# Context first in the DMA queue, keys as TensorE's first work, and one reciprocal for a pair of heads, in a four-layer cross-attention on 8 cores

### What does this kernel compute?

```python
# x: 8 x 112 x 256, ctx_2048: 8 x 375 x 512; per core one of the 8
def big_layer(x, ctx, mask_A, mask_B, Wq, Wk, Wv, Wo, bo, idx_A, idx_B):
    q, k, v = x @ Wq, ctx @ Wk, ctx @ Wv            # 1024 wide, 16 heads of 64
    logits = einsum('bhqd,bhkd->bhqk', q, k) / 8
    col_bias = zeros((112, 375))
    col_bias[:, idx_A] = -20 * (1 - mask_A)[:, None]
    col_bias[:, idx_B] = -20 * (1 - mask_B)[:, None]
    probs = softmax(logits + col_bias)
    return merge_heads(probs @ v) @ Wo + bo + x
```

### Which lines change?

- The first transfer of the queue carries masks, token indices, context piece 0 and its keys weights; the other context pieces and values weights 0 follow, and only then the input and first queries weights. The two small transfers on ScalarE's queue are gone.
- The weights of unit 1 go ahead of the rest of the queries weights. The queries and output weights of layer 1 (and layer 2's) go behind units 4 and 5, the row data behind unit 4.
- The first three pieces (both keys of unit 0, first values product) are TensorE's first work after the warm-up; the queries follow. FILL and QUERY_SLOTS deal the other pieces anew, also in the later layers.
- One reciprocal per pair of heads, after both exponentials. In layer 0 the scaling goes from ScalarE and VectorE to VectorE and GpSimd.
- Context splits come first on ScalarE and VectorE. The one warm-up matmul (of two instructions) between queries and bias is gone.

```diff
-WARM_UP, WARM_UP_AGAIN = 5, 1
+WARM_UP = 5
...
 FILL = (
-    {"queries": "2120", "scores": "20000000", "transpose": "12111211", "attend": "10011010", "output": "01010011", "turn": "1"},
-    {"queries": "0110", "scores": "00000020", "transpose": "21000000", "attend": "21102010", "output": "01001000", "keys2": "0", "turn": "1"},
-    {"queries2": "10", "scores": "01112000", "transpose": "00001010", "attend": "00001000", "output": "0001", "turn": "1"},
-    {"queries": "0010", "scores": "00000000", "transpose": "10100000", "attend": "00100100", "output": "00010000"},
+    {"queries": "4010", "scores": "00000000", "transpose": "11111111", "attend": "11002101", "output": "01000001", "turn": "2"},
+    {"queries": "1010", "scores": "01130001", "transpose": "00200000", "attend": "01010010", "output": "01101000", "keys2": "0", "turn": "1"},
+    {"queries2": "10", "scores": "01111000", "transpose": "00011010", "attend": "00001000", "output": "0001", "turn": "1"},
+    {"queries": "0010", "scores": "00000001", "transpose": "10000000", "attend": "10100100", "output": "00000000"},
 )
+FIRST = 3
-QUERY_SLOTS = ((-1, -1, 0), (-1, 0, 1), (0,), (-1, 0, 2))
+QUERY_SLOTS = ((-1, 0, 0), (-1, 0, 2), (0,), (-1, 0, 3))
...
-NORM = (("act","dve"),("dve","pool"),("dve","pool"),("dve","dve"))
+NORM = (("dve","pool"),("dve","pool"),("dve","pool"),("dve","dve"))
...
+    steps.extend(fill[:FIRST])
+    del fill[:FIRST]
...
+            sp.dma_start(first_flat[:, 0:MASKS_TOKENS + TP + QW], io["first"]).then_inc(sems["dma_ctx0"], 16)
+            for c in range(1, CTC):
+                sp.dma_start(first[:, c], io["ctxT_wk"][c - 1]).then_inc(sems[f"dma_ctx{c}"], 16)
+            sp.dma_start(wv_raw[0][:], io["wv"][0]).then_inc(sems["dma_wv0"], 16)
             sp.dma_start(x_wq[:, 0, :, 0:S + first_quarter], io["xT_wq"]).then_inc(sems["dma_x_wq"], 16)
-            for c in range(CTC):
-                sp.dma_start(first[:, c], io["ctxT_wk"][c]).then_inc(sems[f"dma_ctx{c}"], 16)
-            sp.dma_start(wv_raw[0][:], io["wv"][0]).then_inc(sems["dma_wv0"], 16)
+            unit_weights(1)
             sp.dma_start(wq[:, 0, :, first_quarter:], io["wq"][0][:, :, first_quarter:]).then_inc(sems["dma_wq0"], 16)
-            unit_weights(1)
             sp.dma_start(wo[:, 0], io["wo"][0]).then_inc(sems["dma_wo0"], 16)
-            sp.dma_start(rows_in[:], io["rows"]).then_inc(sems["dma_rows"], 16)
             unit_weights(2)
             unit_weights(3)
             sp.dma_start(wk2_raw[:], io["wk2"]).then_inc(sems["dma_wk2"], 16)
+            unit_weights(4)
+            sp.dma_start(rows_in[:], io["rows"]).then_inc(sems["dma_rows"], 16)
+            unit_weights(5)
+            layer_weights(1)
             sp.dma_start(wq2[:], io["wq2"]).then_inc(sems["dma_wq2"], 16)
             sp.dma_start(wo2[:], io["wo2"]).then_inc(sems["dma_wo2"], 16)
-            layer_weights(1)
-            for u in range(4, 2 * QUARTERS):
-                unit_weights(u)
+            unit_weights(6)
+            unit_weights(7)
...
                     if step == ("queries", 0, 0):
-                        warm_up(WARM_UP_AGAIN)
                         token_bias()
...
             # ScalarE
+            split_context()
...
                     if step == ("queries", 0, 0):
                         token_bias(0)
-                        split_context()
+                    elif step == ("keys", 0, 1):
                         split_values_weights(0)
-                        token_bias(1)
-                        token_bias(2)
...
                     elif step == ("values", 0, 2):
                         split_values_weights(1)
+                        token_bias(1)
+                        token_bias(2)
...
             # VectorE
             def normalise(n):
+                dve.wait_ge(sems["act_exp"], 2 * n + 2)
+                nc.vector.reciprocal(row_inv[:, n % HELD], row_sum[:, n % HELD]).then_inc(sems["dve_inv"], 1)
                 for e in range(2):
-                    dve.wait_ge(sems["act_exp"], 2 * n + e + 1)
-                    nc.vector.reciprocal(row_inv[:, n % HELD, e:e + 1], row_sum[:, n % HELD, e:e + 1]).then_inc(sems["dve_inv"], 1)
...
             token_bias()
+            split_context()
```

More of the change, by code:

```diff
@@ L37 @@
 NOWHERE = T
+MASKS_TOKENS = S + 4
 KV_HEADS, HD2 = 4, 16
@@ L198, in split @@
             return [sb(name + "_hi", shape, F32R), sb(name + "_lo", shape, F32R)]
-        first = sb("first", [P, CTC, TP + QW])
+        first_flat = sb("first", [P, MASKS_TOKENS + CTC * (TP + QW)])
+        first = first_flat[:, MASKS_TOKENS:].rearrange("p (c w) -> p c w", c=CTC)
         ctx_raw, wk_first = first[:, :, 0:TP], first[:, :, TP:]
@@ L225, in program @@
         x_in, norm_w = rows_in[:, 0:C], rows_in[:, 4 * C:5 * C]
-        masks = sb("masks", [BIAS_ROWS, S])
+        masks = first_flat[0:BIAS_ROWS, 0:S]
         bo = [rows_in[:, (1 + i) * C:(2 + i) * C] for i in range(3)]
@@ L235, in program @@
         no_bias = sb("no_bias", [S, T])
-        tok_i = sb("tok_i", [BIAS_ROWS, 4], I32)
+        tok_i = first_flat[0:BIAS_ROWS, S:MASKS_TOKENS].bitcast(I32)
         tok = sb("tok", [BIAS_ROWS, 4])
@@ L257, in program @@
         BIAS_BANKS = (*ps_t, ps_pv)
-        names = """dma_masks dma_rows dma_ctx0 dma_ctx1 dma_ctx2 dma_ctx3 dma_x_wq dma_wk0 dma_wk1 dma_wv0 dma_wv1 dma_wq0 dma_wq1 dma_wo0 dma_wo1
+        names = """dma_rows dma_ctx0 dma_ctx1 dma_ctx2 dma_ctx3 dma_x_wq dma_wk0 dma_wk1 dma_wv0 dma_wv1 dma_wq0 dma_wq1 dma_wo0 dma_wo1
             dma_wk2 dma_wq2 dma_wo2 dma_out
@@ L635, in scale_probs @@
                     if NORM[n // PAIRS][e] == "act":
-                        act.wait_ge(sems["dve_inv"], 2 * n + e + 1)
+                        act.wait_ge(sems["dve_inv"], n + 1)
                         copy(probs[:, n % HELD, e, :], probs[:, n % HELD, e, :], row_inv[:, n % HELD, e:e + 1]).then_inc(sems["act_norm"], 1)
@@ L663, in token_bias @@
                 copy(neg_bias[i][:], BIAS_BANKS[i][0:S, 0:T]).then_inc(sems["act_bias"], 1)
-            act.dma_start(tok_i[:], io["tokens"]).then_inc(sems["dma_masks"], 16)
-            act.dma_start(masks[:], io["masks"]).then_inc(sems["dma_masks"], 16)
+            split_context()
             scored = None
@@ L771, in normalise @@
             def normalise(n):
+                dve.wait_ge(sems["act_exp"], 2 * n + 2)
+                nc.vector.reciprocal(row_inv[:, n % HELD], row_sum[:, n % HELD]).then_inc(sems["dve_inv"], 1)
                 for e in range(2):
-                    dve.wait_ge(sems["act_exp"], 2 * n + e + 1)
-                    nc.vector.reciprocal(row_inv[:, n % HELD, e:e + 1], row_sum[:, n % HELD, e:e + 1]).then_inc(sems["dve_inv"], 1)
                     if NORM[n // PAIRS][e] == "dve":
-                        dve.wait_ge(sems["dve_inv"], 2 * n + e + 1)
+                        dve.wait_ge(sems["dve_inv"], n + 1)
                         nc.vector.tensor_scalar(probs[:, n % HELD, e, :], probs[:, n % HELD, e, :], row_inv[:, n % HELD, e:e + 1], None,
@@ L839, in token_bias @@
             def token_bias():
-                dve.wait_ge(sems["dma_masks"], 32)
+                dve.wait_ge(sems["dma_ctx0"], 16)
                 dve.wait_ge(sems["pool_const"], 3)
-                step_done(nc.vector.tensor_copy(tok[:], tok_i[:]))
+                step_done(nc.vector.tensor_copy(tok[:], tok_i))
                 step_done(nc.vector.tensor_scalar(wrap[:], tok[:], 0.0, float(T), ALU.is_lt, ALU.mult))
@@ L852, in token_bias @@
                 nc.vector.tensor_scalar(one_hot, col, own, None, ALU.is_equal).then_inc(sems["dve_step"], 1)
-                nc.vector.tensor_scalar(gain_hi, masks[:], 1.0, SUPPRESS, ALU.subtract, ALU.mult).then_inc(sems["dve_step"], 1)
+                nc.vector.tensor_scalar(gain_hi, masks, 1.0, SUPPRESS, ALU.subtract, ALU.mult).then_inc(sems["dve_step"], 1)
                 steps[0] += 2
-                step_done(nc.vector.tensor_scalar(gain, masks[:], 1.0, SUPPRESS, ALU.subtract, ALU.mult))
+                step_done(nc.vector.tensor_scalar(gain, masks, 1.0, SUPPRESS, ALU.subtract, ALU.mult))
                 nc.vector.scalar_tensor_tensor(gain_parts, gain_hi.bitcast(F32), is_low[0:BIAS_ROWS], gain, ALU.mult, ALU.subtract).then_inc(sems["dve_bias"], 1)
             token_bias()
+            split_context()
             scored = None
@@ L873, in _ @@
                     piece(NUMBER[step])
-                    if step == ("queries", 0, 0):
-                        split_context()
+                    if step == ("keys", 0, 1):
                         split_first_weights()
@@ L915, in scale_probs @@
                     if NORM[n // PAIRS][e] == "pool":
-                        pool.wait_ge(sems["dve_inv"], 2 * n + e + 1)
+                        pool.wait_ge(sems["dve_inv"], n + 1)
                         nc.gpsimd.tensor_tensor(probs[:, n % HELD, e, :], probs[:, n % HELD, e, :],
@@ L932, in _ @@
                         values_weights(u)
```

(11 more changed lines are left out.)

### What does the profiler show before the change?

One profiled execution on the slowest core, in us unless ns is written; L12 is line 12 of the kernel. 1 busy time (PEld: TensorE's weight loads), 2 busy tenths in 40 slices (PEclk: granted clock), 3 DMA queues, 4 the chain that ended last, 5 costly groups with the idle time before them and its releaser, 6 DMA issues.

```text
span 225.7 us, 4287 instructions; the slowest of 8 cores (220.9 to 225.7 us)
## 1 busy us (share of the span) xinstructions
PE 213.1 (94%) x1493; PEld 189.6 (84%) x1493; DVE 151.6 (67%) x468; ACT 129.7 (57%) x331; POOL 83.0 (37%) x118
## 2 busy tenths in 40 slices
PE   4799999987999999999999998899999999999994
PEld 3549999876998999999888897879988888888892
DVE  0453478746757652865978786478898637988881
ACT  2263598734659332667647575557876624746650
POOL 2032749612075640166946652312857110000000
PEclk9999999997999999999999999999999999999999
DMA  5999979993020376002530322000000000000000
GB/s 78 285 289 319 285 187 283 308 342 107 3 94 0 97 286 270 4 0 93 170 111 1 96 93 93 0 4 0 0 3 0 1 3 0 1 3 0 3 0 20
DMA packets 8260, 22.20 MB, mean 98 GB/s; under 512 B 848, under 2 KB 3776, under 8 KB 7856
## 3 DMA queue, kind: packets, MB, share of 16 engines
q1 hardware_dynamic: 8016, 21.89, 31.4%
q10 hardware_dynamic: 224, 0.04, 0.1%
HBM read 21.82 MB, written 0.11 MB: 97 GB/s over the span
## 4 chain that ended last, share of the span: by engine, by line
PE 78%; DMA 12%; DVE 3%; issue 2%; SPq 2%; POOL 1%; ACT 1%
PE bank L378 43%; PE bank L512 10%; DMA wk_raw<-in_wk 6%; PE bank L497 6%; DMA x_wq<-in_wq 5%; PE bank L562 5%; PE bank L436 4%; PE bank L540 4%; PE bank L529 3%; PE bank L490 2%; POOL wk_lo L895 1%; SPq L347 1%; DVE probs L768 1%; PE bank L400 1%; ACT v L587 1%
## 5 line engine op out<-in xcount | busy, mean ns | idle before, releaser
L895 POOL TENSOR_TENSOR wv_lo<-wv_raw,wv_hi 128x256 fp32r<-128x256 f32 (+1 forms) x46 | 33.8, 764 | 26.6 <-ACT wv_hi L587 26.6
L895 POOL TENSOR_TENSOR wk_lo<-wk_raw,wk_hi 128x256 fp32r<-128x256 f32 (+1 forms) x45 | 33.0, 763 | 27.2 <-ACT wk_hi L587 27.2
L378 PE MATMUL bank<-wv_hi,ctxT_hi 128*125 128x256 f32 (+1 forms) x140 | 42.5, 304 | 0.1
L378 PE MATMUL bank<-wv_hi,ctxT_lo 128*125 128x256 f32 (+1 forms) x140 | 40.2, 287 | 0.0
L378 PE MATMUL bank<-wv_lo,ctxT_hi 128*125 128x256 f32 (+1 forms) x140 | 40.1, 287 | 0.0
L630 ACT ACTIVATE probs<-probs,neg_max 112x375 f32<-112x375 f32 x64 | 38.3, 607 | 0.3 <-DVE neg_max L768 0.3
L587 ACT ACTIVATE pT<-bank 125x336 fp32r<-125x336 f32 x64 | 25.4, 449 | 19.2 <-PE bank L512 18.9
L378 PE MATMUL bank<-ctxT_hi,wk_hi 128*128 128x376 f32 x92 | 32.5, 353 | 0.0
L725 DVE TENSOR_TENSOR v<-bank,v 125x256 fp32r<-125x256 f32 (+1 forms) x39 | 15.7, 408 | 23.2 <-ACT v L587 22.8
L378 PE MATMUL bank<-ctxT_lo,wk_hi 128*128 128x376 f32 x92 | 30.8, 335 | 0.0
L378 PE MATMUL bank<-ctxT_hi,wk_lo 128*128 128x376 f32 x92 | 30.7, 334 | 0.0
(11 more groups left out here) (94 smaller groups left out, 380.6 us busy)
## 6 DMA issues: line engine op xcount, KB each, us to landing
wv_raw<-in_wv SPq DMA_DIRECT2D x11, 512.0 KB, 4.6
wk_raw<-in_wk SPq DMA_DIRECT2D x11, 512.0 KB, 6.3
wo<-in_wo SPq DMA_DIRECT2D x3, 1024.0 KB, 15.4
x_wq<-in_wq SPq DMA_DIRECT2D x2, 1024.0 KB, 9.5
first<-in_ctxT_wk SPq DMA_DIRECT2D x4, 316.0 KB, 8.1
x_wq<-in_wq SPq DMA_DIRECT2D x1, 768.0 KB, 12.2
wv_raw<-in_wv_wide SPq DMA_DIRECT2D x1, 640.0 KB, 8.5
rows_in<-in_rows SPq DMA_DIRECT2D x1, 560.0 KB, 18.1
```

Of the source, the lines that this page charges most:

```text
L378: last = nc.tensor.matmul(dst, lhs(a, c), rhs(b, c), start=(i == 0), stop=(i == total - 1))
L895: return nc.gpsimd.tensor_tensor(dst, raw, hi.bitcast(F32), ALU.subtract)
```

### How long did it take before?

| | us |
|---|---|
| time, median of 3 runs (lowest, highest) | 225.65 (224.69, 226.02) |
| the profiled execution's own time | 227.49 |
| its span on the slowest core, 5 | 225.7 |
| spans of cores 0 to 7 | 223.1, 225.3, 224.0, 220.9, 223.0, 225.7, 223.2, 221.9 |
| mean granted clock of cores 0 to 7 | 1.000, 0.992, 1.000, 1.000, 0.998, 0.992, 1.000, 1.000 |
| TensorE busy | 213.1 (94%) |
| VectorE, ScalarE, GpSimd busy | 151.6, 129.7, 83.0 |
| one scaling of a head's probabilities on GpSimd (16 of them) | 0.812 |
| splits of weights on GpSimd, keys and values together (91 of them) | 66.8 |

### Faster or slower?

New time over old: 1.0267, so slower.

| | before | after |
|---|---|---|
| time, median of 4 runs each (lowest, highest) | 225.56 (224.69, 226.02) | 231.85 (230.26, 233.17) |
| ratio to before, 95% interval | | 1.0267 [1.0215, 1.0318] |
| the profiled execution's own time | 227.49 | 230.26 |
| its span, slowest core | 225.7 | 228.5 |
| TensorE, VectorE, ScalarE, GpSimd busy | 213.1, 151.6, 129.7, 83.0 | 213.6, 161.0, 126.1, 89.4 |

The change makes the kernel 2.7% slower, about 6 us, where 221.2 us was forecast. Ratios leave out executions in which the cores of one die ran over 1% longer than the other's at a lower granted clock. First the two stretches that the forecast was about. This is the timeline of the changed kernel, core 1, with the rows that answer to the earlier trace rows.

The account below looks back on a forecast made before the run. TensorE, busy 94% of the span, was taken to bound the kernel, so only its idle time and slow stretches could be won: 225.65 - 1.5 (opening) - 3 (stall near 50 us) = 221.1 us; predicted 221.2, range 218.3 to 224.3.

Parts of the forecast that it names:

- the two stretches that the forecast was about: The kernel's opening, forecast to gain 1.5 us, and the stall near 50 us, of which 3 us was counted.
- The shared reciprocal: Per pair of heads: saves small VectorE work off the path, costs the first head one exponential's wait; counted as nothing.
- Opening: Kernel start: context lands near 7 us, keys end near 13.5, first values product near 15.4; TensorE 1.5 us ahead by 17.
- The wait for unit 4's weights: Near 50 us: unit 4 ahead of layer 1's weights removes stalls and low clock, 3.9 us on slowest core, 3 counted.
- The strongest way to slower: Layer 0: GpSimd scalings between weight splits delay transposes and split-weight products, with gaps and lower clock; about 228 us; slower 0.08.

### Why was the prediction wrong?

The forecast was 221.2 us, faster; the kernel took 231.85, 2.7% more than before. The main cause is the shared reciprocal, which the forecast priced at nothing. With the two early reciprocals put back and all else left as changed, the kernel takes 222.64 us, 0.984 of before; with the shared one it is 1.027 of before. That is 4.3%, 9.7 us. The shared reciprocal put alone into the kernel before costs 2.1%, 4.8 us. The difference lies mainly in layer 0: in the kernel before GpSimd scales nothing there and the shared reciprocal costs nothing (the layer ends at 81.74 us instead of 82.41), while the change lets GpSimd scale there, and the shared reciprocal ends the layer 3.2 us later (77.83 us instead of 74.59).

**The step that failed: "The shared reciprocal saves small VectorE work off the path, at the price of one exponential's wait for the first head; I count nothing."** The saving is there: 32 reciprocals take 5.3 us where 64 took 10.2. Two costs were missed.

- *The collision.* Before the change VectorE scaled head 0 before the second reciprocal let GpSimd scale head 1. With one reciprocal both start within 0.05 us of each other in 17 of 24 pairs, and VectorE's instruction then takes 1.07 us instead of 0.42: it ends 0.22 us after GpSimd's of 0.81. Over 40 scalings VectorE spends 33.3 us instead of 18.4. In layer 0, where the change also gave GpSimd the second head, one scaling took 4.90 us while GpSimd went through a chain of weight splits and its own scaling; TensorE then stood idle 2.5 of the 10 us from 40 to 50 us, and not at all on the one core where that scaling took 1.45 us. With both reciprocals late but GpSimd released after VectorE's scaling, the kernel takes 0.996 of before, 3.0% less than as changed; with all scaling on VectorE and the shared reciprocal kept, 0.995. By the Trainium skill, page SBUF — State Buffer, § Who interferes with whom, a VectorE `tensor_scalar` in a 2-port mode and GpSimd contend for a shared port pair, and one of them blocks for the whole instruction of the other. The trace agrees that it blocks (1.07 us beside GpSimd, 0.42 alone). The page gives the pair to whichever issues first; in the trace of these 17 pairs VectorE's start is recorded 0.04 us ahead of GpSimd's, and VectorE still ends last, so what decides here is not read from the recorded starts.
- *The lateness.* Head 0's scaling used to run while ScalarE was at head 1's exponential, in time that VectorE waited anyway; now its 0.42 us lies between the second exponential and the next pair's maximum. Waits of VectorE for exponentials rose from 3.1 to 15.3 us. Two late reciprocals instead of two early ones cost 1.3%, 2.9 us; a part of that is the second late reciprocal itself, for in layer 3, where only VectorE scales, the shared one costs 0.7 us and the two late ones 1.3.

The split in two is less sure than the cause: by the ratios collision and lateness are 6.8 and 2.9 us, 9.7 together, by the layer ends of the profiled runs 4.0 and 3.8, 7.8 together. The changed kernel was timed on another occasion than these variants, each against its own runs of before. And in two of its four executions (232.42 and 233.17 us) one core with a mean granted clock of 0.985 set the time, which no trace shows; the profiled one (230.26 us) has 0.999 or 1.000 on every core.

**Opening, forecast 1.5 us: the direction held, the size was larger in the trace.** The first context piece landed at 4.80 us, not near 7. Keys ended at 12.67 (forecast 13.5) and the first values product at 14.39 (15.4). These came near by two misses that offset each other: the landing was 2.2 us early, but the 16 keys matmuls took 7.83 us and not the 6.31 of before, which the forecast had carried over. On this core the first eight took 5.1 us and the other eight 2.7; in the kernel before, behind the queries, the first three took 2.0 us and the other 13 4.3. The granted clock is 1.00 for both. Over the eight cores the product takes 5.8 to 7.4 us before and 6.4 to 8.1 after (on some it also waits for a later context piece); why the first matmuls are slow was not tried. Keys of unit 1 end at 23.41 us instead of 28.74; 2.1 us of that are two queries pieces and 0.7 the scores that had been done by then, so TensorE is 2.5 us ahead. The opening was not timed by itself. The kernel with all of the change but the shared reciprocal is 0.984 of before, the one before with only the later part of the queue reordered (weights of units 4 and 5 ahead of those of layers 1 and 2) 0.988, and the intervals overlap (the spans of their profiled runs are 220.8 and 222.8 us), so what of the 2.5 us reaches the end stays open; some is given back in layer 1, which with the early reciprocals takes 60.29 us against 57.49 with 1.4 us of work more, and there a scaling on VectorE took 3.08 us beside a chain of splits.

**The wait for unit 4's weights, forecast 3 us: held.** The forecast took ScalarE's wait of 3.58 us near 50 us, TensorE's of 2.23 us behind it and the lower clock after that for the work of the queue order. With only the later part of the queue reordered the kernel took 0.988 of before [0.981, 0.996], 2.6 us less; both waits are gone, and the granted clock of the window that had 0.83 is 1.00. Two cores of the kernel before had that lower clock, the other six only the wait; what each of the two is worth was not measured apart.

**The strongest way to slower was put in the wrong place.** The forecast had transposes wait for scalings on GpSimd between weight splits, in layer 0, for 228 us. GpSimd's scaling kept its length, 0.81 us; it was VectorE that waited for GpSimd, in all three layers where both scale. Transposes did wait for scalings, as the forecast had it, but for VectorE's (TensorE's weight loads stand 7.4 us for them, 0.8 before), and with no stretch at the lower clock in the profiled run. Without the shared reciprocal the rest of the change would have met the forecast: 0.984 of 225.56 is 221.9 us, for 221.1 summed, and inside its range.

### What carries over to other kernels?

Merging two small instructions into one also merges what they release: before counting the saving, list who starts on the signal, and whether an engine filled a wait with the work that now comes later. When VectorE and GpSimd work on the same pair of tiles, stagger them, or give both parts to VectorE: two scalings in a row on VectorE (0.74 us) beat one beside GpSimd (1.07 us). Best here was to leave each scaling as early as its own exponential allows (0.984 of before, against 0.995 and 0.996). A group whose mean duration changes while its shape does not (460 to 849 ns) is the first row to look at.

### What did the hardware show that was not expected?

- A VectorE scaling of 112x375 fp32 in SBUF takes 0.42 us alone, 1.07 us when it starts within 0.05 us of a GpSimd `tensor_tensor` of 0.81 us, and it can be held over several GpSimd instructions in a row: 3.08 us beside four splits (2.80 us), 4.90 us over seven GpSimd instructions in a row (three splits, a scaling, and three of four more splits), while GpSimd's own instructions keep their length (0.803 to 0.936 us). What lets VectorE in between two of them in other cases (0.81 us beside splits in the kernel before) was not tried.
- The first matmuls of a kernel can be slow at a granted clock of 1.00: of 16 equal fp32 matmuls that were TensorE's first work but for the warm-up, the first eight took 5.1 us and the other eight 2.7 on the slowest core. How many are slow differs between the cores.
- The wait for a DMA of 3.58 us on ScalarE cost more than TensorE's idle 2.23 us: 12 matmuls behind it ran in 2.44 us instead of 1.44, at the lower clock level for a part of the window (0.83 granted). With the wait gone, the same window has 1.00.
